# Graph, mixer and expert layer on one core: combine stage and experts become one block, fill rows are written first and copied later, expert weights start earlier

## The diff under test

- The two stages become one block; each engine goes from its combine loop into its expert loop and waits for what it needs by semaphores.
- The expert weights are one array `w12` that lies where the node rows, `W_again` and other arrays of the combine stage lay. The first experts' weights, `b1` and `b2` are loaded once the combine stage has read those arrays for the last time; the other experts' weights after the fill rows, the table and the last scatter.
- The fill rows are no longer written from SBUF behind each part, in two transfers of 1,024 and 20 bytes a row. 2,048 rows of them are written to a new DRAM array `fill_rows` near the start of the combine stage, and after `used` is known 128 rows are copied from there, DRAM to DRAM, in one transfer for each part. The spare part is written at that early place as well. Both stand in the sync engine's program after the loads of `x2` and ahead of the loads of `xt`, the tiles of x.
- The table of tiles is worked out with one tile on each partition and spread to one row by a TensorE product with ones.

The diff without the moved and the newly indented lines:

```diff
-        with ExitStack() as ctx:
+        ctx = ExitStack()
...
-            def clear(eng, half):
-                eng.wait_ge(zero_in, 3)
-                eng.wait_ge(free_in, 1)
-                for e in range(half, E, 3):
-                    first = eng.value_load(free_row[0:1, e:e + 1], min_val=0, max_val=E * PART - P)
-                    eng.dma_start(xs_rows[ds(first, P), 0:D], zero[:, :]).then_inc(s_scat[0] if half == 2 else cleared, 16)
-                    eng.dma_start(xs_rows[ds(first, P), D:XW], fill_tail[:, e, :]).then_inc(s_scat[0] if half == 2 else cleared, 16)
+        FILLS = 64
+        by_pool = range(14, E)
+        def clear(eng, unit, own, done):
+            eng.wait_ge(cleared, FILLS)
+            eng.wait_ge(free_in, 1)
+            first = nc.values_load_multi_w_load_instructions(free_row[0:1, own.start:own.stop], engines=(unit,), min_val=0, max_val=E * PART - P,
+                                                             skip_runtime_bounds_check_because="a place in an expert's part")[1]
+            for e in own:
+                eng.dma_start(xs_rows[ds(first[e - own.start], P), :], fill_rows[e * P:(e + 1) * P, :]).then_inc(done, 16)
...
+        ctx.close()
+        node_ctx.close()
+        experts_ctx = ExitStack()
+        w12 = sb("w12", [P, E, 2, F * KD], ctx=experts_ctx)
...
+        EARLY = 3
...
                     for c in range(NT // HX):
                         sp.dma_start(x2[:, c * HX:(c + 1) * HX, :], mix_rows[...]).then_inc(s_hx[min(c, 1)], 16)
-                    pipeline(sp, NT, [(0, load_x)])
-                    clear(sp, 0)
+                sp.wait_ge(zero_in, 3)
                     spare = xs_rows[SPARE:SPARE + E * P, :].rearrange("(i p) f -> p i f", p=P)
-                    sp.dma_start(spare[:, :, 0:D], zero[:, :].unsqueeze(1).to_broadcast([P, E, D])).then_inc(cleared, 16)
-                    sp.dma_start(spare[:, :, D:XW], fill_tail[:, E:2 * E, :]).then_inc(cleared, 16)
-                    sp.wait_ge(cleared, 32 * (E - len(range(2, E, 3)) + 1))
+                for i, to in enumerate((fill_rows.rearrange("(i p) f -> p i f", p=P), spare)):
+                    sp.dma_start(to[:, :, 0:D], zero[:, :].unsqueeze(1).to_broadcast([P, E, D])).then_inc(cleared, 16)
+                    sp.dma_start(to[:, :, D:XW], fill_tail[:, i * E:(i + 1) * E, :]).then_inc(cleared, 16)
+                pipeline(sp, NT, [(0, load_x)])
+
+                def ready(e):
+                    sp.wait_ge(s_w[e % WS], 32 * (e // WS + 1))
+                    sp.sem_inc(w_ready, 1)
+                wait(sp, own_in, NT - 1)
+                wait(sp, xg_in, NT - 1)
+                sp.dma_start(b1[:, :, :], a["ffn_b1"][:, :, :]).then_inc(consts.sem, 16)
+                for e in range(E):
+                    if e == EARLY - 1:
+                        wait(sp, w_ps, NT - 1)
+                        sp.dma_start(b2[:, :, :], a["ffn_b2"].partition_broadcast(P)).then_inc(b2_in, 16)
+                    if e == EARLY:
+                        clear(sp, mybir.EngineType.SP, range(0, 7), cleared)
+                        sp.wait_ge(tabled, 2)
+                        wait(sp, xo_in, NT - 1)
+                        sp.wait_ge(cleared, FILLS + 16 * by_pool.start)
+                        for c in range(2):
+                            sp.wait_ge(s_scat[c], 32 * len(range(c, NT, 2)) + (1 - c) * 16 * len(by_pool))
+                    load_weights(sp, e)
+                    if e:
+                        ready(e - 1)
+                ready(E - 1)
...
                     pipeline(act, NT, [(8, keep_values), ...])
-                    clear(act, 1)
+                clear(act, mybir.EngineType.Activation, range(7, by_pool.start), cleared)
+                act.wait_ge(tabled, 2)
+                act.wait_ge(cleared, FILLS + 16 * by_pool.start)
+                for c in range(2):
+                    act.wait_ge(s_scat[c], 32 * len(range(c, NT, 2)) + (1 - c) * 16 * len(by_pool))
...
+                pe.wait_ge(tabled, 1)
+                pe.matmul(pX[:, 0:2 * TILES], ones[0:TILES, :], spread[0:TILES, :, :].rearrange("p i j -> p (i j)"), start=True, stop=True).then_inc(spread_ps.sem, 1)
...
-                    line.do(dve.tensor_tensor(tj[:, 0, :, :], te[0:1, 1, :]..., jn[:, :]..., ALU.is_le))
-                    line.do(dve.tensor_tensor(tj[:, 1, :, :], tj[:, 0, :, :], te[0:1, 0, :]..., ALU.mult))
-                    line.do(dve.tensor_reduce(tv[:, 0:2, :], tj[:, :, :, :], AX.X, ALU.add))
...
+                line.do(dve.tensor_scalar(after_part[:, 1, :], te[:, 1, :], step_no[:, 0:1], None, ALU.is_le))
+                line.do(dve.tensor_tensor(after_part[:, 0, :], after_part[:, 1, :], te[:, 2, :], ALU.mult))
+                line.do(dve.tensor_reduce(of_tile[:, :], after_part[:, :, :], AX.X, ALU.add))
+                dve.tensor_tensor(spread[0:TILES, :, :], ident[...], of_tile[...], ALU.mult).then_inc(tabled, 1)
+                wait(dve, spread_ps, 0)
+                dve.tensor_tensor(row_of[:, :], pX[0:1, 0:TILES], tile_row[0:1, :], ALU.add)
+                dve.tensor_scalar(expert_of[:, :], pX[0:1, TILES:2 * TILES], float(E - 1), None, ALU.min).then_inc(tabled, 1)
+                dve.wait_ge(tabled, 2)
```

More of the change, by code:

```diff
@@ L49 @@
 TILES = (2 * N + E * (P - 1)) // P
-SLOTS = TILES * P
 PART = NP + P
@@ L184, in build @@
         agg_rows = dram("agg_rows", (GROUPS * G, P, D))
-        cst = sb("cst", [P, 4 * P + 16 + SJ + 2 * NT + 1 + HG * H + 2 * E + 2 * P + G + 4 + 2 * NT + 2 * E])
+        cst = sb("cst", [P, 4 * P + 16 + SJ + 2 * NT + 1 + HG * H + 2 * E + 2 * P + G + 4 + 2 * NT + 2 * E + TILES])
         ident, tri, ones, same_win = (cst[:, i * P:(i + 1) * P] for i in range(4))
@@ L200, in build @@
         place_no, fill_no = cst[:, o + G + 4:o + G + 4 + 2 * NT], cst[:, o + G + 4 + 2 * NT:o + G + 4 + 2 * NT + 2 * E]
+        o += G + 4 + 2 * NT + 2 * E
+        tile_row = cst[:, o:o + TILES]
         eps = sb("eps", [P, 3])
@@ L207, in build @@
         row_of = sb("row_of", [1, TILES], I32)
+        fill_rows = dram("fill_rows", (E * P, XW))
         qT_x2 = sb("qT_x2", [P, NT * D])
@@ new lines, in build @@
+        ctx = ExitStack()
+        mdw = sb("mdw", [P, 2, DW * 2 * H], ctx=ctx)
+        HX = 5
+        wn2, hw = sb("wn2", [P, D], ctx=ctx), sb("hw", [P, 2, D], ctx=ctx)
+        s_hx, rms_in = [sem("s_hx0"), sem("s_hx1")], sem("rms_in")
+        consts.expect(1)
+        mdg = sb("mdg", [P, NT, 2, H], ctx=ctx)
+        es = sb("es", [P, 4, NT, H], ctx=ctx)
+        md_win = dram("md_win", (2 * P * DW, 2 * H))
+        s_mdw, al_in, al_ex, al_done, scale_in = sem("s_mdw"), sem("al_in"), sem("al_ex"), sem("al_done"), sem("scale_in")
@@ new lines, in build @@
+        lr = sb("lr", [P, 2], U32, ctx)
+        ti = sb("ti", [P, E], I32, ctx)
+        free_row = sb("free_row", [1, E], I32, ctx)
+        after_part = sb("after_part", [P, 2, E], ctx=ctx)
+        of_tile = sb("of_tile", [P, 2], ctx=ctx)
+        spread = sb("spread", [P, 2, TILES], ctx=ctx)
+        zero = sb("zero", [P, D], ctx=ctx)
+        fill_tail = sb("fill_tail", [P, 2 * E, XW - D], ctx=ctx)
+        te = sb("te", [P, 3, E], ctx=ctx)
+        free_in, tabled, zero_in = sem("free_in"), sem("tabled"), sem("zero_in")
@@ new lines, in build @@
+        cleared = sem("b2_in")
+        betb = sb("betb", [P, D], ctx=ctx)
+        gtw = sb("gtw", [P, KD, E], ctx=ctx)
+        gtb = sb("gtb", [P, E], ctx=ctx)
+        xg = sb("xg", [P, 2, D], ctx=ctx)
+        lgt = sb("lgt", [P, 2, 2, E], ctx=ctx)
+        tk = sb("tk", [P, 2, 2, E], ctx=ctx)
+        last = sb("last_equal", [P, 2, 2], ctx=ctx)
+        both = sb("both", [P, 2, E], ctx=ctx)
+        pick = sb("pick", [P, 2, REC], ctx=ctx)
+        prod2 = sb("prod2", [P, 2, 2, E], ctx=ctx)
@@ new lines, in build @@
+        slot_x = sb("slot_x", [P, 2, 2], U32, ctx)
+        ysc = sb("ysc", [P, 2, 2, XW], ctx=ctx)
+        res = sb("res", [P, 2, D], ctx=ctx)
+        st = sb("st", [P, 2, 2, 8], ctx=ctx)
+        nT = sb("nT", [P, 2, KD, P], ctx=ctx)
+        yt = sb("yt", [P, 2, D], ctx=ctx)
+        yT = sb("yT", [P, 2, KD, P], ctx=ctx)
+        pA = [ps(ctx, f"pa{i}") for i in range(4)]
+        pW, pG, pX, pY = ps(ctx, "pW_"), ps(ctx, "pG_"), ps(ctx, "pX_"), ps(ctx, "pY_")
+        consts.expect(3 + KD)
@@ new lines, in build @@
+        s_AG, s_xo = [sem(f"s_AG{c}") for c in range(2)], [sem(f"s_xo{c}") for c in range(2)]
+        lr_in, own_in, agg_in, aT_ps = Count(sem("lr_in")), Count(sem("own_in")), Count(sem("agg_in")), Count(sem("aT_ps"), 4)
+        aT_a, aT_v, w_ps = Count(sem("aT_a"), 2), Count(sem("aT_v"), 2), Count(sem("w_ps"))
+        nT_ps, nT_sb, g_ps, yT_ps, yT_sb = (Count(sem(n)) for n in ("nT_ps", "nT_sb", "g_ps", "yT_ps", "yT_sb"))
+        s_scat = [sem(f"s_scat{c}") for c in range(2)]
+        xt = sb("xt", [P, 2, D], ctx=ctx)
@@ new lines, in build, with norm_counts @@
+        hw_in = Count(sem("hw_in"))
```

(62 more changed lines are left out.)

1033 lines of the change are left out of this document (452 added, 581 removed).

## What the kernel has to compute

```python
def reference(x, src, dst, ...):
    xn = _layernorm(x, axis=-1)
    x = x + _L0_gnn_ref(xn, edge_index, ...) + _L0_mix_ref(xn[None], ...)[0]
    x = x + _L0_ffn_ref(_layernorm(x, axis=-1)[None], ...)[0]
    return x
def _L0_ffn_ref(x, gate_w, gate_b, w1, b1, w2, b2, gamma, beta):
    gate_logits = x @ gate_w + gate_b
    topk_vals, topk_idx = jax.lax.top_k(gate_logits, K)          # K = 2
    topk_w = jax.nn.softmax(topk_vals, axis=-1)
    h = jax.nn.relu(jnp.einsum('bsh,ehf->bsef', x, w1) + b1)     # 16 experts, 256 -> 512
    expert_out = jnp.einsum('bsef,efh->bseh', h, w2) + b2        # 512 -> 256
    sel = jnp.take_along_axis(expert_out, topk_idx[:, :, :, None], axis=2)
    y = x + jnp.sum(topk_w[..., None] * sel, axis=2)
    return (y - mean(y)) / jnp.sqrt(var(y) + EPS) * gamma + beta
```

## Where the time went without the edit

| what | value |
|---|---|
| time, median of 3 runs (range) | 1465.53 us (1458.53 to 1471.26) |
| profiled execution, time and span | 1478.6 us, 1476.8 us |
| busy share of the span, TensorE / VectorE / ScalarE / GpSimd | 79% / 68% / 35% / 52% |
| combine stage in the trace | from 783 us to 1152 us |
| TensorE busy, 820 to 900 us | 78.93 of 80 us |
| expert stage: TensorE busy, 1170 to 1200 us / 1200 to 1300 us | 23.50 of 30 us / 97.36 of 100 us |

### One profiled run, no edit

The page is one execution under the profiler, slowest core; times in us unless marked ns, Lnnn a source line. Parts: engine busy times, 40 slices in busy tenths (PEclk is TensorE's granted clock), DMA queues, the critical chain, the costliest instruction groups (busy, mean ns, idle before and its releaser), DMA issues. The chain is left out here.

```text
span 1476.8 us, 30693 instructions
## 1 busy us (share of the span) xinstructions
PE 1160.5 (79%) x6192; PEld 943.9 (64%) x6193; DVE 1009.1 (68%) x2992; ACT 511.8 (35%) x2126; POOL 774.1 (52%) x830
## 2 busy tenths in 40 slices
PE   4996598989899888766671999999991389999950
PEld 4664466666667665544450888888871379999940
DVE  6565388888888887755583589898874145555539
ACT  2553233333333332211212555665631123333320
POOL 2001776766767677767601556676754044555543
PEclk9998599999999999988795999999995699999985
DMA  6162677888888787767667433333306892222244
GB/s 197 40 100 84 129 239 244 251 251 247 257 250 261 244 253 226 226 190 215 190 161 242 162 108 129 130 123 118 121 33 132 251 355 70 72 72 72 72 136 160
DMA packets 222119, 251.50 MB, mean 170 GB/s; under 512 B 59814, under 2 KB 197523, under 8 KB 218547
## 3 DMA queue, kind: packets, MB, share of 16 engines
q1 hardware_dynamic: 181891, 142.83, 31.5%
q0 software_dynamic: 28752, 97.37, 22.1%
q10 hardware_dynamic: 11360, 10.03, 2.5%
HBM read 136.46 MB, written 113.70 MB: 169 GB/s over the span
## 5 line engine op out<-in xcount | busy, mean ns | idle before, releaser
L740 POOL DMA_INDIRECT rows<-node_rows,srcT x391 | 408.6, 1045 | 179.6 <-issue 86.2
L1053 PE MATMUL pO<-rows,pw 128*128 x1184 | 331.8, 408 | 40.0 <-DVE acc L836 31.0
L836 DVE SCALAR_TENSOR_TENSOR acc<-acc,rsc,pO 128x257 f32<-128x257 f32 x592 | 281.6, 476 | 52.6 <-PE pO L1053 31.6
L1053 PEld LDWEIGHTS pO<-rows,pw 128*128 128x128 f32 x1184 | 211.9, 198 | 93.5 <-issue 68.7
L1416 PE MATMUL pW_<-W_again,aT 128*128 128x256 f32 x800 | 182.7, 382 | 0.7 <-DVE res L1484 0.7
L1416 PEld LDWEIGHTS pW_<-W_again,aT 128*128 128x128 f32 x800 | 149.7, 192 | 19.6 <-DVE res L1484 1.2
L1771 PEld LDWEIGHTS pHe<-xeT,w1e 128*128 128x128 f32 x1024 | 128.6, 198 | 14.6 <-DVE w1e L1796 11.3
L1771 PE MATMUL pHe<-xeT,w1e 128*128 128x128 f32 x1024 | 129.0, 281 | 10.8 <-DVE xeT L1789 10.8
L1745 ACT ACTIVATE hT<-pHe,b 128x128 f32<-128x128 f32 x256 | 73.0, 368 | 169.1 <-PE pHe L1771 158.9
L1860 POOL DMA_INDIRECT g_rows<-yw,xe x64 | 64.7, 1011 | 121.8 <-DVE yw L1823 116.6
L1780 PE MATMUL pYe<-w,hT 128*128 x512 | 122.5, 383 | 3.2 <-issue 3.0
(11 more groups left out here) (333 smaller groups left out, 2004.8 us busy)
## 6 DMA issues: line engine op xcount, KB each, us to landing
agg_rows<-acc SPq DMA_DIRECT2D x296, 256.0 KB
w<-in_ffn_w SPq DMA_DIRECT2D x32, 512.0 KB, 5.4
xe<-xs_rows ACTq DMA_DIRECT2D x64, 130.5 KB, 2.1
rows<-node_rows,srcT POOLq DMA_INDIRECT x391
w<-g_rows SPq DMA_DIRECT2D x24, 256.0 KB, 6.1
node_rows<-xna SPq DMA_DIRECT2D x25, 136.0 KB, 1.7
xna<-in_x SPq DMA_DIRECT2D x5, 640.0 KB, 10.8
mix_rows<-hx SPq DMA_DIRECT2D x25, 128.0 KB
```

The costliest lines, as they stand in the source:

```text
L740: pool.indirect_dma_start(rows[:, k % RING, :], None, node_rows[:, :], at_row(srcT[:, k:k + 1])).then_inc(s_rows[k % len(s_rows)], 16)
L836: dve.scalar_tensor_tensor(out=acc[:, k % VA, s % HG, 0:D + 1], in0=before, scalar=rsc[:, g % V2, s:s + 1], in1=pO[n % PB][:, 0:D + 1], op ...
L1053: pe.matmul(pO[n % PB][:, 0:D + 1], pw[:, s // HG, s % HG, :], rows[:, ds(at[s % 4], 1), 0:D + 1].rearrange("p c f -> p (c f)"), start=Tru ...
```

## A guess before measuring

The prediction took TensorE to bound both stages once they run, so only the combine stage's start and the passage to the experts counted: +28 - 26, about 2 us, gave 1467 us, expected between 1444 and 1485 us.

## On the chip

The edit hardly moved the run time (-0.49%).

| | kernel before | changed kernel |
|---|---|---|
| median, 10 runs each (range) | 1470.34 us (1458.53 to 1474.54) | 1460.62 us (1454.00 to 1468.20) |
| ratio, 95% interval | 1 | 0.9951 (0.9928 to 0.9974) |
| span of the profiled execution | 1476.8 us | 1457.0 us |

What follows compares the result with a forecast made beforehand.

Steps and rivals of the forecast that it cites:

- The loss: Combine stage's start: two early writes ahead of the first x tile delay it two times 12 to 14 us; 26 us lost.
- The 2 us for TensorE's clock: Combine stage's start: TensorE idles while the x tile is late and its clock falls again; about 2 us more lost.
- The gain: Passage to the experts: the second tile's products begin near 1147 instead of 1173.5 us; 26 us gained, shorter table included.
- What was to stay: Passage: copying 16 times 128 fill rows, 8 to 13 us from the issue, then about 5 us for the first tile.
- the spare part's 14 to 16 us: Passage to the experts: writing the spare part leaves this place, and its 14 to 16 us with it.
- Early weights: Passage: with three experts' weights there, the second tile follows about 5 us after the first, near 1147 instead of 1173.5 us.
- The table was hidden: Passage: the shorter table is hidden behind the fills and is included in the 26 us gained.

## Looking back

### Why the prediction was right in its parts and wrong in its sum

The forecast was 28 us lost at the start of the combine stage (26 us of waiting for x tiles, 2 us for TensorE's clock), 26 us gained at the passage to the experts, together 2 us slower. Measured was a gain of 0.5% (0.9951 of the time before, 0.9928 to 0.9974), about 7 us. Main cause, counted in the profiles from the stage's start: 17 us less from the row counts to the first expert tile and 10 us less from there to the last product, against 19 us lost because the x tiles queue behind the early fill writes.

- **The loss was mis-sized; this is the step that failed.** That the x tiles would land late by their place in the sync engine's queue, and that a TensorE-bound stage would not win it back, was right: the first residual came 19.1 us later and the row counts 19.6 us later. With the two first x tiles issued ahead of the fills the kernel took 0.9886 of the time before, and with the fills cut into pieces behind the x tiles 0.9802. The trace shows the transfers landing in the order of their issue: the two large early writes at 814.7 and 826.0 us, the x tile behind them by 827.9 us. The Trainium skill's page "DMA: Bandwidth & Descriptors" says in its section "Queues, rings and completion order" that each DMA engine consumes the descriptors of a ring in order; the trace agrees, with 25.05 us of waiting for an x tile against 5.07 us. The size was wrong: 26 us of waiting were forecast and 20 us came. The forecast took 12 to 14 us for each of two write pairs, from the landing time of one pair, 14 to 16 us, less some backlog. But the sync engine spent 10.1 us on the first pair (797.22 to 807.35 us) and 10.1 us on the second (807.35 to 817.48 us), and the x tile landed 20 us later. A landing time is more than a pair adds to the next transfer's wait. A single pair in a nearly empty queue, in the kernel with the spare part moved alone, shows the rest (KB, us to landing; from the first issue at 1066.8 us to the last landing 14.1 us); that its 4 us more are the start and the end of a transfer, which overlap in a full queue, is a reading and not shown:

```profile
xs_rows<-zero SPq DMA_DIRECT2D x1, 2048.0 KB, 11.2
...
xs_rows<-fill_tail SPq DMA_DIRECT2D x1, 40.0 KB, 13.6
```

- **The 2 us for TensorE's clock were about right.** TensorE stood for 19.31 us, its granted clock was 0.50 between 828 and 835 us (1.2 of 2.4 GHz), and the sixteen products that followed took 5.38 us. In the kernel before the same products took 3.72 us, at a granted clock of 1.00 (829.4 to 839.4 us). The 1.7 us are too few to be seen in the stretch to the counts, 294.9 us instead of 294.5 us, which scatters by 5 us. The products in both kernels, before first:

```profile
829.91 3.72 PE L1416 MATMUL pW_<-W_again,aT 128*128 128x256 f32 x16 [0.27 <-DVE res L1484]
...
836.38 5.38 PE L1560 MATMUL pW_<-W_again,aT 128*128 128x256 f32 x16 [19.31 <-DVE res L1660]
```

- **The gain had the right size, in part by luck.** 26 us were forecast and 27 us came (34.3 to 17.4 us, and 263.1 to 252.9 us). What was to stay came as forecast: 11.0 us from the first copy's issue to the first row load (8 to 13 forecast) and 4.8 us from there to the first tile's turn (about 5). But the forecast named the spare part's 14 to 16 us as what leaves. Moved alone, the spare part gave 2.2 us there, and 0.9983 of the time. Behind it lay a second limit that the forecast didn't see: GpSimd wrote five of the sixteen parts after its last scatters and then drained for 7.16 us at the end of its block, until 1149.0 us, while the spare part landed only a little later, and the block ended at 1152.7 us. One block has no such end at the passage; its GpSimd drain comes at 1431.6 us. With the spare part moved, GpSimd's fills given to the other engines as well, and two blocks kept, the passage fell to 23.5 us and the kernel to 0.994, as much as the whole change. With one block and fills still written from SBUF (and the early writes cut up behind the x tiles) the passage took 22.7 us; copies in DRAM made it 18.3 us.
- **Early weights were not what made the second tile early.** With all weights loaded late but b2 early, the stretch from the first tile to the last product was 251.3 us, against 252.9 us with three experts early, and the second tile's products followed the first turn after 6.7 us, against 6.1 us; with b2 late as well it was 260.9 us and 15.3 us. What cost 8 to 10 us was the order: a wait for three row tiles, then 2 MB of b2, and only then the second expert's weights.
- **The table was hidden, as forecast.** With the early writes cut up behind the x tiles, the passage took 18.1 us with the old table and 18.3 us with the new one.

What stays open: when the sync and scalar engines alone wrote the fills from SBUF, each landed 2.6 to 2.8 us after its issue, where with GpSimd's five parts beside them it was 5.4 to 6.4 us; whether the third queue or the denser issue made this wasn't tried apart. With six experts loaded early and the others behind three row tiles, the first tile was turned 2.7 us sooner; why this was lost again by the last product isn't shown. Nor was it tried to load the x tiles by another queue during the early writes.

### What to carry to other kernels

Work that is moved off one critical place must be put where its queue and the DMA engines have room: the same 4 MB of fill rows cost 20 us ahead of the first x tiles and nothing when cut up behind them, 0.9802 instead of 0.9951. Before crediting a removed wait with its full length, look for the wait that ends just before it, at the end of a block every engine's drain, and price a transfer in a full queue by the spacing of its neighbours (here 10.1 us for a pair), not by its landing time (14 to 16 us).

### What was not expected of the hardware

- At the end of a block GpSimd's drain took 7.16 us after direct fills and scatters, and 6.34 us after scatters alone; TensorE's took 1.08 us there, the scalar engine's 0.16 us. The Trainium skill's page "VectorE: DVE Perf Modes" names, in its section "The DRAIN you can't avoid", only a flush after each vector operation and a constant drain of about 12 ns on all five engines; GpSimd's drain in these traces is neither, and the measurement decides.
- A DRAM-to-DRAM copy of 1,044-byte rows was quicker than filling the same rows from SBUF in two transfers: 18.3 us instead of 22.7 us from the counts to the first tile's turn, both with the early writes cut up behind the x tiles.
